# Head-group scores issued in turn, a new order inside the slot, and places and index loads one slot ahead

### Which function is being tuned?

```python
q, k, v = silu(n @ Wq), silu(n @ Wk), n @ Wv          # n = layernorm(x); q and k are then rotated
# per chunk of 128 tokens and head, S is the state carried from chunk to chunk:
scores  = einsum('bthd,bshd->bhts', qi, ki) * D       # D: decay, causal
o       = einsum('bhts,bshd->bthd', scores, vi) + (qi * decay_q) @ S
S       = lam_C * S + (ki * decay_k)^T @ vi
y       = group_rmsnorm(o * sigmoid(n @ Wg1 @ Wg2)) * weight
x       = x + layernorm(y @ Wo)
h       = layernorm(x)
top2    = top_k(h @ router, 2);  score = softmax(top2)
routed  = sum over the 2 experts of score * ((silu(g) * u) @ w2[e]),  g, u = split(h @ w1[e])
shared  = (silu(h @ w_gate) * (h @ w_up)) @ w_down
out     = x + layernorm(routed + shared)
```

### Which lines change?

On TensorE, `scores(2)` now issues groups 2 and 3 in turn, as groups 0 and 1 were; values, state, update and projections stand in a new order. The lists of ScalarE, VectorE and GpSimd get a matching order. The places of the last sequence are allotted a slot earlier (`rank`, `allot`, `store_last`), the index loads of the first four tiles stand ahead of the last stores of shared rows, and two of the remaining shared pieces stand between the table instructions. The transposes of the first tile move into the last slot. The diff, cut:

```diff
@@ sync
-            run_slots(sp, slot)
+            run_slots(sp, slot, CHUNKS + 2)
             sp.wait_ge(tables_ready, 2)
             sp.wait_ge(meta_out, 128 * SEQS + 16)
...
             for j in range(4):
                 gather_index(j, j)
+            slot(SEQS, 2, {"ffn"})
             sp.wait_ge(x1_out, 16 * CHUNKS)
@@ tensor
                 def scores(g):
-                    scores_free(g)
                     for i in range(4):
-                        last = score(g, i)
-                    last.then_inc(scores_ready, 1)
+                        last_even, last_odd = score(g, i), score(g + 1, i)
+                    last_even.then_inc(scores_ready, 1)
+                    last_odd.then_inc(scores_ready, 1)
...
-                even(0)
                 if "project" in on:
...
-                odd(0)
-                even(1)
                 if "attend" in on and c == 2:
...
+                even(0)
+                odd(0)
+                even(1)
                 if "route" in on:
...
-                if isinstance(t, int) and t == CHUNKS + 1:
-                    pe.wait_ge(decayed, 4 * CHUNKS)
-                    rank(LAST)
...
+                even(2)
...
                 odd(1)
                 even(3)
-                even(2)
+                if "attend" in on:
...
+                    scores(0)
+                odd(2)
                 if "project" in on:
...
                     projection(0, A1)
-                if "attend" in on:
...
-                    for i in range(4):
-                        last_even, last_odd = score(0, i), score(1, i)
...
-                odd(2)
-                if "attend" in on:
...
-                            nc.tensor.matmul(A0[:, k * P:(k + 1) * P], state[:, k, :], qd[:, k, :],
...
                 if "attend" in on:
+                    pe.wait_ge(q_decayed, t + 1)
+                    pe.wait_ge(v_spread, t + 1)
+                    if c:
...
+                            nc.tensor.matmul(A0[:, k * P:(k + 1) * P], state[:, k, :], qd[:, k, :],
...
                     values(0)
+                    scores_free(2)
+                    scores_free(3)
                     scores(2)
-                odd(3)
-                if "project" in on:
...
-                    projection(1, A2)
+                    values(1)
                 if "norm" in on:
...
                     product(A5[:, 0:D], [([nT[:, a, k, :] for a in range(2)], [wO[:, a, k, :] for a in range(2)])
                                          for k in range(KT)]).then_inc(attn_ready, 1)
+                odd(3)
                 if "attend" in on:
-                    values(1)
-                    scores(3)
-                    values(2)
-                odd(4)
-                even(4)
...
-                    values(3)
                     if c < CPS - 1:
...
                         last.then_inc(update_ready, 1)
+                odd(4)
+                if "attend" in on:
+                    values(2)
+                    values(3)
+                if "project" in on:
...
+                    projection(1, A2)
+                if isinstance(t, int) and t == CHUNKS:
+                    pe.wait_ge(decayed, 4 * CHUNKS)
+                    rank(LAST)
+                even(4)
...
+                odd(5)
+                even(5)
+                if isinstance(t, int) and t == CHUNKS + 2:
+                    pe.wait_ge(tables_ready, 2)
+                    rows_T(0, 0, 0)
@@ vector
                 if "attend" in on:
                     decay(0)
-                odd_low(2)
+                odd(1)
                 if "attend" in on:
                     decay(1)
...
+                odd_low(2)
                 if "attend" in on:
                     decay(2)
+                    decay(3)
+                even(2)
...
+                if isinstance(t, int) and t == CHUNKS + 1:
+                    allot(SEQS)
...
+                if isinstance(t, int) and t == CHUNKS:
+                    allot(LAST)
...
-            piece_left()
-            allot(SEQS)
-            piece_left()
...
             then(nc.vector.tensor_tensor(tri[:, :, :], k32("upto").rearrange("p (a b) -> p a b", b=EXPERTS),
                                          tiles_f[:, :].unsqueeze(1).broadcast_to(eights), ALU.mult))
+            piece_left()
...
+            piece_left()
@@ gpsimd
+                if isinstance(t, int) and t == CHUNKS + 1:
+                    store_last(LAST)
...
-            for rb in (LAST, SEQS):
+            def store_last(rb):
                 pool.wait_ge(spots_ready, rb + 2)
...
+            store_last(SEQS)
```

More of the change, by code:

```diff
@@ L594, in piece, with rows_T @@
                 last.then_inc(piece_ready, 1)
+            def rows_T(j, i, m):
+                pe.wait_ge(gathered[i % 4], 16 * (m + i // 4 + 1))
+                if not isinstance(j, int) or j:
+                    pe.wait_ge(eT_lo, j)
+                for k in range(KT):
+                    last = nc.tensor.transpose(A5[:, k * P:(k + 1) * P], got[i % 4][:, k * P:(k + 1) * P], ident)
+                last.then_inc(eT_ready, 1)
             def slot(b, c, on):
@@ L729, in slot @@
                 even(3)
-                even(2)
+                if "attend" in on:
+                    pe.wait_ge(kT_copied, t + 1)
+                    pe.wait_ge(qT_copied, t + 1)
+                    if isinstance(t, int) and t == 0:
+                        pe.wait_ge(zeroed, 1)
+                    scores_free(0)
+                    scores_free(1)
+                    scores(0)
+                odd(2)
                 if "project" in on:
@@ L738, in slot @@
                     projection(0, A1)
-                if "attend" in on:
[L740 to L745, removed]
-                    for i in range(4):
-                        last_even, last_odd = score(0, i), score(1, i)
-                    last_even.then_inc(scores_ready, 1)
-                    last_odd.then_inc(scores_ready, 1)
-                odd(2)
+                if "norm" in on:
+                    pe.wait_ge(normed, tt + 1)
+                    if "route" in on:
+                        pe.wait_ge(top_found, uu + 1)
+                    for k in range(KT):
+                        last = nc.tensor.transpose(A5[:, k * P:(k + 1) * P], y[:, k * P:(k + 1) * P], ident)
+                    last.then_inc(nT_ready, 1)
                 if "attend" in on:
@@ L806, in slot @@
                         last.then_inc(update_ready, 1)
+                odd(4)
[3 more added lines that the diff above has]
+                if "project" in on:
+                    if "attend" in on:
+                        pe.wait_ge(kT_copied, t + 1)
+                    projection(1, A2)
[4 more added lines that the diff above has]
+                if isinstance(t, int) and t == CHUNKS + 1:
+                    pe.wait_ge(ranked, 2 * LAST + 3)
+                    rank(SEQS)
+                if isinstance(t, int) and t == 0:
+                    pe.wait_ge(set_sum, 5)
+                    for i in range(4):
+                        last = nc.tensor.matmul(FB1[:, 0:P], pmax[:, 2 + i:3 + i].broadcast_to((P, P)), ident, start=i == 0, stop=i == 3)
+                    last.then_inc(set_all, 1)
+                odd(5)
[3 more added lines that the diff above has]
+                    rows_T(0, 0, 0)
             run_slots(pe, slot, CHUNKS + 2)
@@ L814, in _ @@
             pe.wait_ge(stage_lo, 3 * EXPERTS)
[L815 to L826, removed]
             def tile_slot(j, i, m):
@@ L958, in slot @@
                         set_high(0, 1)
+                if isinstance(t, int) and t == 0:
+                    act.wait_ge(nw_folded, 2)
+                    set_squares(1, 0)
+                even_high(5)
+                even_high(0)
+                if isinstance(t, int) and t == 0:
+                    act.wait_ge(set_in[2], 64)
+                    set_squares(2, 0)
                 if "norm" in on:
@@ L986, in slot @@
                     nc.scalar.activation(kT[:, :, :].rearrange("p j t -> p (j t)"), A2[:, :].bitcast(F16), ACT.Copy).then_inc(kT_copied, 1)
-                if isinstance(t, int) and t == 0:
-                    set_high(1, 0)
-                odd(1)
-                even_high(2)
+                    act.wait_ge(stack_T, t + 1)
+                    nc.scalar.activation(qT[:, :, :].rearrange("p j t -> p (j t)"), A1[:, :].bitcast(F16), ACT.Copy).then_inc(qT_copied, 1)
+                even(3)
+                even(1)
+                odd(0)
+                odd(1)
+                even_high(1)
+                if "expert" in on and c == 0:
+                    expert_sum(0)
+                if isinstance(t, int) and t == 0:
+                    act.wait_ge(set_in[2], 64)
+                    set_squares(2, 1)
+                if "expert" in on and c == 3:
+                    expert_hi(1)
+                odd(2)
+                odd_high(1)
                 odd_high(2)
-                even_high(4)
+                if "norm" in on:
```

(156 more changed lines are left out.)

152 lines of the change are left out of this document (19 added, 133 removed).

### What does the profiler show before the change?

One profiled execution on the slowest core, in us unless ns is written; L12 is line 12 of the kernel. 1 busy time (PEld: TensorE's weight loads), 2 busy tenths in 40 slices (PEclk: granted clock), 3 DMA queues, 4 the chain that ended last, 5 costly groups with the idle time before them and its releaser, 6 DMA issues. The chain is left out here.

```text
span 1068.8 us, 27626 instructions
## 1 busy us (share of the span) xinstructions
PE 928.0 (87%) x7892; PEld 645.2 (60%) x7893; DVE 683.1 (64%) x1876; ACT 563.2 (53%) x1123; POOL 585.9 (55%) x580
## 2 busy tenths in 40 slices
PE   3777999999989989989999898499999999999920
PEld 1445766666766756766667666356666666666610
DVE  4578888787888878788878775334444444444435
ACT  3645666656556656656556543134444444444424
POOL 2353556656666566656556455335555555555447
PEclk9668999999999999999999999799999999999975
DMA  8111312212221222222222121055333333333355
GB/s 296 42 35 61 95 36 80 86 52 84 69 74 58 75 65 72 79 64 69 64 64 80 50 64 29 25 139 116 59 59 56 59 59 59 59 56 58 49 159 177
DMA packets 84532, 80.97 MB, mean 76 GB/s; under 512 B 29168, under 2 KB 77440, under 8 KB 84320
## 3 DMA queue, kind: packets, MB, share of 16 engines
q1 hardware_dynamic: 68768, 61.56, 19.3%
q0 software_dynamic: 15712, 18.76, 10.8%
HBM read 54.06 MB, written 27.30 MB: 76 GB/s over the span
## 5 line engine op out<-in xcount | busy, mean ns | idle before, releaser
L540 PE MATMUL bank<-rT,wF 128*128 128x256 f16 x1536 | 191.4, 278 | 17.9 <-DVE sg L1196 17.4
L540 PE MATMUL bank<-w1s,eT 128*128 x852 | 197.8, 383 | 3.1 <-DVE eT L1529 3.1
L1699 POOL DMA_INDIRECT shared_d<-res,sidx x71 | 112.3, 1582 | 124.0 <-DMA shared_d<-res,sidx 102.4
L540 PEld LDWEIGHTS bank<-rT,wF 128*128 128x128 f16 x1536 | 144.6, 99 | 45.9 <-DVE sg L1196 20.7
L1548 DVE SCALAR_TENSOR_TENSOR eg<-bank,exp_scale,eg 128x512 f32<-128x512 f32 x71 | 53.3, 751 | 170.1 <-PE bank L540 170.1
L540 PEld LDWEIGHTS bank<-w1s,eT 128*128 128x128 f16 x852 | 83.9, 98 | 90.7 <-issue 6.6
L1623 POOL TENSOR_TENSOR rcs<-qk,c 128x1024 f32<-128x1024 f32 x32 | 75.9, 2372 | 88.0 <-ACT qk L998 88.0
L540 PE MATMUL bank<-wA,xT 128*128 128x512 f16 x384 | 105.5, 417 | 13.5 <-ACT qT L980 8.6
L1281 DVE SCALAR_TENSOR_TENSOR sd<-bank,sc,c 128x512 f32<-128x512 f32 x128 | 94.0, 745 | 26.5 <-PE bank L629 26.5
L540 PE MATMUL bank<-w2s,eaT 128*128 x852 | 104.7, 273 | 0.6 <-issue 0.6
L540 PE MATMUL bank<-wF,aT 128*128 128x256 f16 x768 | 92.8, 280 | 6.5 <-DVE aT L1187 6.5
(11 more groups left out here) (201 smaller groups left out, 1690.0 us busy)
## 6 DMA issues: line engine op xcount, KB each, us to landing
stage<-in_L_ffn_w SPq DMA_DIRECT2D x48, 512.0 KB, 3.6
xin<-in_L_attn_x SPq DMA_DIRECT2D x32, 128.0 KB, 2.2
res_d<-x SPq DMA_DIRECT2D x32, 128.0 KB
rows_d<-rows SPq DMA_DIRECT2D x32, 128.0 KB, 1.8
shared_d<-ysh SPq DMA_DIRECT2D x32, 128.0 KB, 1.7
cx<-res_d SPq DMA_DIRECT2D x8, 512.0 KB, 4.6
cs<-shared_d SPq DMA_DIRECT2D x8, 512.0 KB, 6.2
out<-cs SPq DMA_DIRECT2D x8, 512.0 KB, 2.9
```

The lines of the kernel that those rows point to most:

```text
L540: last = nc.tensor.matmul(bank, left, right, start=i == 0, stop=i == len(steps) - 1)
L1699: nc.gpsimd.indirect_dma_start(out=shared_d[:, :], in_=res[k][:, :], in_offset=None, out_offset=bass.IndirectOffsetOnAxis(ap=sidx[k][:, 0: ...
```

### How long did it take before?

| | |
|---|---|
| median of 3 runs | 1066.36 us (1065.34 to 1071.8) |
| the profiled execution | 1070.76 us, span 1068.8 us |
| PE busy | 928.0 us (87%) |
| DVE busy | 683.1 us (64%) |
| ACT busy | 563.2 us (53%) |
| POOL busy | 585.9 us (55%) |
| mean granted TensorE clock | 0.939 |

### What happened to the run time?

The edit saved 6.1% of the run time.

| | before | after |
|---|---|---|
| median, four runs each | 1067.26 us | 1002.80 us (1002.3 to 1004.1) |
| ratio | | 0.939 (95% interval 0.936 to 0.942) |
| profiled execution, and its span | 1070.76 us, 1068.8 us | 1004.12 us, 1002.0 us |
| PE busy | 928.0 us | 888.5 us |
| mean granted clock | 0.939 | 0.955 |

What follows compares the result with a forecast made beforehand. The prediction took TensorE to bound the slots. Scores, handover and clock terms summed to 23 us gained, less 6 us for new gaps, giving 1049 us, range 1034 to 1066 us.

Steps and rivals of the forecast that it cites:

- TensorE sets the pace: In the slots: TensorE busy 65.44 of 70 us, so only shortening its own work or the 4.6 us of gaps pays.
- Minus 6 us for new gaps: In the slots: score, decay and values closer together on TensorE and VectorE open new gaps, 6 us subtracted.
- Scores of groups 2 and 3 in turn: In each chunk on TensorE: 0.4 instead of 0.8 us, about 0.35 us saved, 11 us over 32 chunks.
- The handover gives 12 us: Before the expert tiles: earlier places and index loads take 7 us off the rows wait, 3 off the split; clock 2.
- the clock term: First expert tile: runs 5.06 instead of 2.76 us with the clock down after the wait; 2 us may come back.
- The way to the slow side: Values 2 and 3 behind both decays: 1 us further wait a chunk, 32 us, gives 1075 us; slower by over 1%: 0.13.

### Why was the prediction wrong?

The main cause: the new order inside the slot, on TensorE, VectorE, ScalarE and GpSimd together, with groups 2 and 3 of the scores side by side as part of it. With that order alone, and the handover as before, the kernel took 1015.8 us, 0.955 of the time before, 47 us less; a sequence of four slots fell from 76.7 to 69.5 us, the changed kernel's own figure. For eight sequences that is some 57 us in the traces, where the prediction had 11 us for the scores less 6 us for new gaps; it is more than the 47 us because the traced execution of before, 1070.8 us, is 8 us longer than the median of before on the chip of that comparison, 1063.0 us, and because the old handover takes 5.6 us longer under the new order. The rest is the change of the handover to the expert tiles: 11.5 us between the trace of the kernel with the new order alone and that of the changed kernel (spans 1013.5 and 1002.0 us); the ratios, taken on different chips, would make it 17 us.

Point by point:

**"TensorE sets the pace, it is busy 65.44 of 70 us, so there is little to gain but its own work."** This was the first step that failed. Busy time is not work. The same 3593 matmuls of 20 slots showed 357.7 us busy before and 337.5 us after. A matmul of 256 columns is drawn some 273 ns long while the next of its kind starts 109 ns later, so a pause of up to 0.16 us between two does not show at all, a longer one shows 0.16 us too short, and a stretch at half clock (1.2 instead of 2.4 GHz) counts as busy twice over. Taken from starts alone, with a short interval of each pair of neighbouring kinds as its cost, the 7.2 us that a sequence lost are about 4 us of waits and pauses, 1 us of half clock and 2 us of TensorE's own work. How much of a sequence is called work depends on which interval is taken as the cost (64 to 67 us before, 62 to 65 after); the three differences hardly move with it. The 2 us of work are mostly two things: the second pair of score groups standing together, 4 times 0.33 us, and the values of groups 2 and 3 in one run of 16 matmuls, 0.58 us instead of twice 0.36 in each slot. The Trainium skill, "Perfetto Trace Analysis", at its top, calls matmul busy time a bad metric for how close a kernel is to the roofline, because matmuls are pipelined, and its section "Identifying the Most-Contended Engine" points to the busy share of the weight loads as one of two better ones. The trace agrees: the weight loads were busy 259.5 of 383.4 us, 68%, and after 254.5 of 347.6, 73%, so there was more room than the 93% of the matmuls let see.

**"Minus 6 us for new gaps, by judgement."** This step failed in its sign. The new order took gaps away: TensorE's named waits over 20 slots fell from 24.0 to 7.9 us. The two that vanished were 12.6 us for banks of the shared expert, mostly behind the allotment of places on VectorE with its 1.23 us wait for a store, and 4.6 us for the copy of the queries on ScalarE. Neither was in the prediction, though both stood in the trace of before.

**"Scores of groups 2 and 3 in turn save 0.35 us a chunk, 11 us."** The saving on TensorE is there (8 matmuls in 0.33 us, where two groups of 4 took 0.33 each), but it does not come from issuing in turn: with the groups one after the other, side by side, the eight took 0.34 us and a sequence was the same within 0.1 us. And on its own it brings nothing: put into the kernel before, it gave a ratio of 1.002 (0.999 to 1.005), because TensorE then waited up to 1.6 us in a slot for the decay that frees group 3's bank. So the term was right as work, and in the old lists none of it came out as time. Inside the new order, where little of it is waited away, some 1.3 us a sequence of TensorE's time are saved there; what of the kernel's time that is was not run apart.

**"The handover gives 12 us: 7 for the gathered rows, 3 for the split, 2 of clock."** This term held as a sum. From the last output transposes to the first tile the changed kernel takes 45.9 us, and with the handover put back 57.3: 11.4 us. The wait for rows went in full (7.6), the one for the split fell by 2.0 only, and the clock term came back, the first tile taking 2.76 instead of 5.06 us. Moving the index loads alone, in the kernel before, was worth 0.8%, 9 us, and took that way from 51.7 to 41.6 us. What was missed is that the new order of the slot makes the old handover 5.6 us longer (57.3 against 51.7 us), so that against the kernel before only 5.8 us are left of the 11.4. What the early places bring beside the index loads was not run.

**The way to the slow side, decays 2 and 3 behind one another.** It did not happen with all lists changed: no wait of values for a decay is among TensorE's waits of after. But the coupling was rightly seen: with only TensorE's list in the new order, TensorE waited 26.0 us in 280 for a decay, and the kernel was 11% slower.

Why did no part of the new order show the gain? The runs point to this: VectorE, ScalarE and GpSimd each work off one list in order, and a wait moved out of one place lands at a later item. TensorE's longest wait in the slots of before was 2.3 us once in a sequence, for pieces of the shared expert that stood in VectorE's list behind the placing of the previous sequence. With that placing moved later the kernel was 1.7% slower, with it moved earlier 0.3% faster, though either removed the wait. TensorE's old list among the new ones, and the new among the old, each cost 11%. The Trainium skill, "PSUM — Partial Sum Buffer", section "Engine vs sequencer instructions", says that the queues of these three engines are strict first in, first out, and that matmuls start and complete in program order; the trace agrees for VectorE: in that placing it stood 1.23 us for a store, and the two pieces behind it in its list, on which TensorE waited for 2.33 us, started only after it.

What stays open: which moves of the other lists match which moves of TensorE's. Only TensorE's list was exchanged as a whole; VectorE's, ScalarE's and GpSimd's were not exchanged one by one. The split into work, waits and clock above is an accounting of intervals and was not tested by a run.

### What carries over to other kernels?

Judge a stretch where TensorE looks full by how many matmuls it gets through and by the intervals between their starts, not by its busy share: at 93% busy there were 7 us of 77 to be had, and some 5 of them were waits, pauses and half clock. When engines run fixed lists, treat the lists of one stage as one object: half of a reordering can be far worse than none, and the largest visible wait taken away alone may be worth little of what the whole order is, here 3 us against 47. A saving on the busiest engine may not count where the engine that hands it its next input cannot keep up with the new distance.

### What did the runs show of the hardware?

Two groups of matmuls that use different halves of the rows overlap even when four of one are issued and then four of the other: starts mostly 12 to 14 ns apart, 0.34 us for eight, against mostly 3 to 4 ns apart and 0.33 us issued in turn. The Trainium skill, "TensorE: Matmul & The Clock Gate", part 3 on packing small matmuls, says that small matmuls at different tile positions run concurrently in the array; the trace agrees, and shows that here the two had only to be neighbours.

After each run of value matmuls in f32 the next product of another kind started 0.20 us or more behind the last of them, in both kernels and with no engine named for it, where f16 products of 256 columns follow one another at 0.11 us. Whether that is a cost of the change of kind was not tested. A run of 8 value matmuls took 0.36 us to the next start, one of 16 took 0.58 us (from the changed kernel):

```profile
389.10 0.64 PE L656 MATMUL bank<-sd,vw 128*32 128x128 f32 x16
389.68 1.47 PE L541 MATMUL bank<-wA,xT 128*128 128x512 f16 x6
```

The clock fell with the waits. In the slots of before, from 110 to 600 us, it stood at half for 10.2 us, in three stretches of 3.4 us that begin at 224.7, 378.3 and 531.9 us. Each lies at the end of a wait for the pieces, of 2.30, 2.33 and 2.24 us; the same wait in the two sequences between, of 2.28 and 2.27 us, was followed by none. Behind the one of 2.33 us six matmuls of the projection took 2.77 instead of 1.46 us (from before):

```profile
362.75 1.46 PE L540 MATMUL bank<-wA,xT 128*128 128x512 f16 x6
...
379.08 2.77 PE L540 MATMUL bank<-wA,xT 128*128 128x512 f16 x6
```

In the changed kernel it did not fall from 110 us to 594 us, behind the last full slot, and with the places moved early alone not from 110 to 600 us. From 110 to 600 us it was low for 51 us with TensorE's old list among the new ones, and for 53 us with TensorE's new list among the old.
